# A causal mask added by VectorE while it takes the row maxima, instead of by TensorE

## The diff under test

TensorE no longer adds the mask: its matmul of an identity and a triangular tile, one per unit, is gone, and the last score matmul of the unit closes the accumulation. VectorE takes the maximum with one `tensor_tensor_reduce` per head and unit. It adds a mask tile in SBUF to the scores, writes the sums back over the scores in PSUM, and leaves the maximum in `rowmax`. The mask tile is 512 columns wide, zero except for the triangle in its last 128; a unit of w keys uses its last w columns. `bf16` identity and mask are gone from the setup, and unused helpers (`Step`, `pipelined`) are dropped.

```diff
-        identb = sb("identb", [P, P], bf16)
-        maskb = sb("maskb", [P, P], bf16)
+        causal_add = sb("causal_add", [P, SEQ], f32)
...
-            for m, v in ((ident, 0.0), (ident16, 0.0), (identb, 0.0), (maskb, 0.0), (halfneg, -0.5)):
+            for m, v in ((ident, 0.0), (ident16, 0.0), (causal_add, 0.0), (halfneg, -0.5)):
                 pool.memset(m[:, :], v).then_inc(consts_ready, 1)
...
-            pool.affine_select(out=maskb[:, :], in_=maskb[:, :], compare_op=ALU.is_ge, fill=NEG, base=0,
+            pool.affine_select(out=causal_add[:, SEQ - P:SEQ], in_=causal_add[:, SEQ - P:SEQ], compare_op=ALU.is_ge, fill=NEG, base=0,
                                pattern=[[-1, P]], channel_multiplier=1).then_inc(consts_ready, 1)
...
                 dve.wait_ge(a_done, u + 1)
+                if u == 0:
+                    dve.wait_ge(consts_ready, 7)
                 if j == 0:
                     wait(dve, nm_chain, 2 * n - 2)
-                dve.tensor_reduce(rowmax[:, n % 2, heads[0]:heads[-1] + 1, s],
-                                  PS[:, u % 2, 0:len(heads) * w].rearrange("p (i c) -> p i c", c=w),
-                                  AX.X, ALU.max).then_inc(a_read, 1)
+                for i, a in enumerate(heads):
+                    scored = PS[:, u % 2, w * i:w * i + w]
+                    last = dve.tensor_tensor_reduce(scored, scored, causal_add[:, SEQ - w:SEQ], 1.0, NEG, ALU.add, ALU.max,
+                                                    rowmax[:, n % 2, a, s:s + 1])
+                last.then_inc(a_read, 1)
...
                 for i, a in enumerate(heads):
-                    pe.matmul(PS[:, u % 2, w * i:w * i + w], q_stack(n)[0:STACK, a, P * s:P * s + P],
-                              k_stack(n)[0:STACK, a, 0:w], start=(i == 0), stop=False)
-                pe.matmul(PS[:, u % 2, 0:len(heads) * w].rearrange("p (i c) -> p i c", c=w)[:, :, w - P:w],
-                          identb[:, :], maskb[:, :].unsqueeze(1).to_broadcast([P, len(heads), P]),
-                          start=False, stop=True).then_inc(a_done, 1)
+                    last = pe.matmul(PS[:, u % 2, w * i:w * i + w], q_stack(n)[0:STACK, a, P * s:P * s + P],
+                                     k_stack(n)[0:STACK, a, 0:w], start=(i == 0), stop=(i == len(heads) - 1))
+                last.then_inc(a_done, 1)
```

More of the change, by code:

```diff
@@ L57, in nth @@
     return order.index(name) + 1
[L60 to L89, removed]
 def wait(eng, sem, value):
@@ L104, in wait_apart @@
     eng.sem_inc(tally, 1)
[L107 to L124, removed]
 def unrolled(n, stages):
@@ L493, in _ @@
         def _(pool):
-            for m, v in ((ident, 0.0), (ident16, 0.0), (identb, 0.0), (maskb, 0.0), (halfneg, -0.5)):
+            for m, v in ((ident, 0.0), (ident16, 0.0), (causal_add, 0.0), (halfneg, -0.5)):
                 pool.memset(m[:, :], v).then_inc(consts_ready, 1)
-            pool.wait_ge(consts_ready, 5)
-            for m in (ident, ident16, identb):
+            pool.wait_ge(consts_ready, 4)
+            for m in (ident, ident16):
                 pool.affine_select(out=m[:, :], in_=m[:, :], compare_op=ALU.not_equal, fill=1.0, base=0,
                                    pattern=[[-1, P]], channel_multiplier=1).then_inc(consts_ready, 1)
-            pool.affine_select(out=maskb[:, :], in_=maskb[:, :], compare_op=ALU.is_ge, fill=NEG, base=0,
+            pool.affine_select(out=causal_add[:, SEQ - P:SEQ], in_=causal_add[:, SEQ - P:SEQ], compare_op=ALU.is_ge, fill=NEG, base=0,
                                pattern=[[-1, P]], channel_multiplier=1).then_inc(consts_ready, 1)
-            pool.wait_ge(consts_ready, 9)
+            pool.wait_ge(consts_ready, 7)
             for n in range(3):
@@ L1090, in _ @@
             pe.matmul(bank(0), ones[:, :], wdkv_sb, start=True, stop=True).then_inc(setup_pe, 1)
-            pe.wait_ge(consts_ready, 9)
+            pe.wait_ge(consts_ready, 7)
             pe.wait_ge(heads_in, 32)
```

## What the kernel has to compute

```python
scores = jnp.einsum('bhsl,bhtl->bhst', q_lat, c)
scores = scores * (1.0 / np.sqrt(L).astype(np.float32))
mask = jnp.tril(jnp.ones((Sx, Sx), dtype=bool))
scores = jnp.where(mask, scores, -jnp.inf)
w = jax.nn.softmax(scores, axis=-1)
```

## Baseline

| | |
|---|---|
| time, median of 3 runs | 760.09 us (759.38 to 761.88) |
| profiled execution, its own time | 760.32 us |
| its span | 758.6 us |
| mean granted clock of TensorE, share of full | 0.973 |
| TensorE matmul (PE) busy | 675.1 us, 89% |
| TensorE weight load (PEld) busy | 326.1 us, 43% |
| VectorE (DVE) busy | 352.4 us, 46% |
| ScalarE (ACT) busy | 343.9 us, 45% |
| GpSimd (POOL) busy | 321.0 us, 42% |

### One profiled run, no edit

One profiled execution on the slowest core, in us unless ns is written; L12 is line 12 of the kernel. 1 busy time (PEld: TensorE's weight loads), 2 busy tenths in 40 slices (PEclk: granted clock), 3 DMA queues, 4 the chain that ended last, 5 costly groups with the idle time before them and its releaser, 6 DMA issues.

```text
span 758.6 us, 12334 instructions
## 1 busy us (share of the span) xinstructions
PE 675.1 (89%) x3900; PEld 326.1 (43%) x3900; DVE 352.4 (46%) x749; ACT 343.9 (45%) x509; POOL 321.0 (42%) x435
## 2 busy tenths in 40 slices
PE   5685788999989898878887899999999999999995
PEld 4554444454434343333333444444444444444442
DVE  3644596676666767338777121232123211322222
ACT  1344356656656556523444555126520654046511
POOL 3089766676673333444444233123322333123321
PEclk9788899999999999999999999999999999999999
DMA  7122653422233232029110000010000000010001
GB/s 156 46 71 68 167 126 92 118 75 86 71 86 99 73 97 60 2 88 356 56 56 1 0 0 1 14 42 0 0 0 29 28 0 0 14 41 0 0 0 55
DMA packets 55511, 43.14 MB, mean 57 GB/s; under 512 B 31088, under 2 KB 45488, under 8 KB 55472
## 3 DMA queue, kind: packets, MB, share of 16 engines
q1 hardware_dynamic: 52352, 36.35, 17.1%
q0 software_dynamic: 3120, 6.29, 2.7%
HBM read 26.77 MB, written 12.71 MB: 52 GB/s over the span
## 4 chain that ended last, share of the span: by engine, by line
PE 75%; DVE 9%; POOL 5%; issue 4%; ACT 3%; DMA 2%; SPq 1%; ACTq 0%; DVEq 0%; POOLq 0%
PE PS L1281 29%; PE PS L1318 15%; PE PS L1238 10%; PE PS L1263 4%; PE PS L1195 4%; PE PS L1143 3%; DVE rowmax L901 2%; PE PS L1212 2%; PE PS L1163 2%; POOL p_nw L523 2%; PE PS L1197 1%; PE PS L1221 1%; POOL REG_P L586 1%; PE PS L1132 1%; DVE small L988 1%
## 5 line engine op out<-in xcount | busy, mean ns | idle before, releaser
L1281 PE MATMUL PS<-REG_P,REG_W 128*128 (+1 forms) x1024 | 224.8, 382 | 2.1 <-ACT STK L743 2.0
L1281 PEld LDWEIGHTS PS<-REG_P,REG_W 128*128 (+1 forms) x1024 | 100.5, 98 | 123.7 <-issue 5.9
L690 ACT ACTIVATE REG_P<-PS,kscale 128x512 f32<-128x512 f32 x160 | 105.9, 687 | 89.9 <-PE PS L1212 40.7
L901 DVE TENSOR_REDUCE rowmax<-PS 128x1 f32<-128x512 f32 (+3 forms) x176 | 108.3, 628 | 68.9 <-PE PS L1197 68.8
L603 POOL TENSOR_TENSOR OT<-STK,OT 128x512 f32 x64 | 73.9, 1155 | 148.2 <-ACT OT L746 148.2
L1041 DVE SCALAR_TENSOR_TENSOR STK<-PS,sup,STK 128x512 f32<-128x512 f32 x64 | 48.1, 751 | 162.5 <-ACT STK L743 105.1
L1318 PE MATMUL PS<-REG_W,OT 128*128 128x512 f16 x512 | 111.2, 379 | 0.0
L547 POOL TENSOR_SCALAR_AFFINE_SELECT REG_P<-REG_P 128x256 f32<-128x256 f32 (+1 forms) x160 | 57.3, 361 | 97.4 <-ACT REG_P L690 97.4
L746 ACT ACTIVATE OT<-STK 128x512 f32 x64 | 40.3, 630 | 86.8 <-DVE STK L1041 86.8
L1195 PE MATMUL PS<-STK 96*128 96x512 f16 (+3 forms) x256 | 65.2, 306 | 14.1 <-DVE rowmax L901 10.6
L1318 PEld LDWEIGHTS PS<-REG_W,OT 128*128 128x128 f16 x512 | 50.1, 98 | 60.4
(11 more groups left out here) (149 smaller groups left out, 826.3 us busy)
## 6 DMA issues: line engine op xcount, KB each, us to landing
STK<-SX SPq DMA_DIRECT2D x48, 128.0 KB, 3.0
STK<-SK SPq DMA_DIRECT2D x48, 128.0 KB, 3.4
REG_W<-in_L_attn_x SPq DMA_DIRECT2D x16, 256.0 KB, 3.2
SX<-REG_W SPq DMA_DIRECT2D x16, 256.0 KB, 3.1
SK<-REG_W SPq DMA_DIRECT2D x16, 256.0 KB, 2.0
STK<-in_L_attn_x SPq DMA_DIRECT2D x16, 256.0 KB, 2.8
out_x<-WoT SPq DMA_DIRECT2D x16, 256.0 KB, 2.0
REG_W<-in_L_ffn_w_gate POOLq DMA_DIRECT2D x1, 2048.0 KB, 12.2
```

Source lines behind the costliest of these rows:

```text
L690: act.activation(prob[:, n % 2, k, :], bank(2 + v % 2), ACT.Exp, scale=kscale[:, 2:3])\
L901: dve.tensor_reduce(rowmax[:, n % 2, heads[0]:heads[-1] + 1, s], PS[:, u % 2, 0:len(heads) * w].rearrange("p (i c) -> p i c", c=w), AX.X, ...
L1281: last = pe.matmul(bank(2 * m + u), w_gu[:, m, k, bass.ds(i * P, P)], x2T[:, part * GROUPS + k, bass.ds(c * CHUNK, CHUNK)], start=(k == 0 ...
```

## A guess before measuring

It took TensorE to carry most of the attention chain, with VectorE's maxima where score units stand close. VectorE's added work less TensorE's return made net 1.0 us per group, 16 us in all, giving 776 us, range 757 to 800.

## On the chip

Slower: a run takes 1.3% more time than it did.

| | before | after |
|---|---|---|
| time, median of 4 runs each | 759.74 us | 771.27 us |
| ratio, 95% interval | | 1.013 (1.0099 to 1.016) |
| span of the profiled execution | 758.6 us | 770.0 us |
| mean granted clock of TensorE | 0.973 | 0.952 |

The changed kernel is slower by 1.3%, about 11.5 us. First the page of the changed kernel, its busy times and the granted clock of TensorE in 40 slices of the span (each digit in tenths, 9 for 90% or more).

A forecast was written before the change was run, and what follows sets the result against it.

The forecast's parts named there:

- the term that it rested on: Attention, units where the chain waits for VectorE: longer maxima add some 1.5 us per group, about 0.3 us more from two-head units.
- The step that failed: Attention stage, each group of four heads: VectorE's added waits less TensorE's return leave net 1.0 us, 16 us in all.
- TensorE gives back 0.8 us: Attention, elsewhere in each group: eleven mask matmuls removed, 0.85 us per group on the chain, at most 13.6 us over 16 groups.
- VectorE's term: VectorE's maxima, each group: eleven reductions of 6.9 us become sixteen two-input instructions of 9.5 us, 2.6 us more.
- The four-head unit, which was given 1.1 us more: First maxima of the four-head unit, where the chain already waits for VectorE: 1.1 us of the 2.6 us added per group.
- 13.0 us as the period of all 16 groups: Attention stage: repeats every 13.0 us, 16 times; VectorE busy 9.6 us of it before, about 12.2 us after.

## Review

### Why the prediction was right in its number and wrong in its reason

The forecast was 776 us, slower, with a range of 757 to 800 us; the kernel took 771.27 us, against 759.74 us before. The direction and the range held, but by luck. The mechanism did not: nearly all of the measured loss came from a term that the forecast did not have, while the term that it rested on was about nothing.

**The main cause.** The kernel lost its 11.5 us to TensorE's clock. In the profiled execution, in the last seven of 16 groups of heads, six stretches began in which the granted clock was 0.50 instead of 1.00; there were none in the kernel before. These seven groups took 103.06 us instead of 90.38 us, 12.7 us more, while the eight periods ahead of them took 122.96 us instead of 123.79 us. With idle matmuls added at TensorE's waits, and VectorE's work unchanged, the clock stayed at 1.00, the seven groups took 91.11 us, and the whole kernel 760.1 us, 0.9976 of the 761.84 us that the kernel before took beside it (0.9951 to 1.0002). So 11.95 of the 12.7 us came back with the clock, and 0.7 us are left at full clock.

**The step that failed.** The prediction said that VectorE's longer maxima add 1.8 us per group where TensorE waits for them, that TensorE gives back 0.8 us, and that a net 1.0 us in each of 16 groups makes 16 us. At full clock, the period of a group (from the end of one group's maxima to the end of the next group's) of the changed kernel was 13.05 us against 13.00 us, and 16.17 us against 16.27 us in the early groups. The net was about nothing. The two halves run alone show what made it up: without the mask matmuls and with the old reductions a full-clock period was 12.43 us, 0.57 us less; with the mask matmuls kept and VectorE's new instructions it was 13.67 us, 0.67 us more. In the early groups these were 0.40 us less and 0.36 us more. The whole direct price was thus little over a third of the 1.8 us forecast at most, and TensorE's gain covered it.

**Why VectorE's term was too large.** The prediction priced the new instruction by a neighbour, a scalar-tensor-tensor of 0.742 us at 512 columns, with 0.097 us less for each 128 columns fewer, which gave 9.5 us per group against 6.9 us for the old reductions. The new instruction took 0.678, 0.567, 0.455 and 0.324 us at 512, 384, 256 and 128 columns, 4 x 2.024 = 8.1 us per group. Consecutive instructions also overlap: at 128 columns they started 0.25 us apart, as in the four-head unit of one group of the changed kernel:

```profile
246.23 0.33 DVE L852 CUSTOM_DVE_ANT_0 PS<-PS,causal_add 128x128 f32<-128x128 f32 x1
...
246.48 0.33 DVE L852 CUSTOM_DVE_ANT_0 PS<-PS,causal_add 128x128 f32<-128x128 f32 x1
...
246.98 0.14 DVE L852 DVE_READ_ACCUMULATOR2_ANT rowmax<- 128x1 f32 x1
```

VectorE's busy time rose by 1.04 us per group, not by 2.6 us. The four-head unit, which was given 1.1 us more, ran from 246.02 to 247.12 us, 1.10 us against 0.69 us: 0.4 us more.

The prediction also took 13.0 us as the period of all 16 groups, and worked out from 44.28 busy us in 60 that VectorE is busy 9.6 of 13.0 us, 12.2 us after the change. Those 60 us lie among the early groups, whose period was 16.27 us. In a late group VectorE was busy 8.91 of 13.00 us before and 10.10 of 13.05 us after, so it had more idle time to take up the added work than the prediction gave it.

**What the prediction left out.** It had no term for TensorE's clock, which was 1.00 all through the late groups of the kernel before. It counted the mask matmuls as a cost alone. With them gone, and the old reductions back on VectorE (which then leave out the mask), three half-clock stretches began in the last seven groups; a group with one took 14.09 us against 12.43 us without, so a stretch took back 1.66 us where a group had won 0.57 us. That kernel came out at 758.76 us, only 0.5% below the kernel before. With VectorE's new instructions and the mask matmuls kept, one stretch began; with both halves of the change, six. The one-stretch kernel took 768.72 us, 0.9% more than the kernel before: there the direct price, which TensorE's gain no longer covers, costs most of the time. Undoing the change for the four-head unit alone brought the six to three and the time to 765.62 us, a ratio of 1.0038 (1.001 to 1.0067). So it took both halves to bring the six stretches that make up the changed kernel's loss; VectorE's half alone costs 6.9 us, most of it by its direct price.

**What stays open.** Why the clock falls in one group and holds in the next, with the same instructions. The waits do not settle it: in the changed kernel the longest wait for VectorE was 0.82 us in each of the seven late groups, the one that kept its clock among them; with VectorE's half alone it was 0.76 us in each, and the clock fell in one; with TensorE's half alone it was 0.59 to 0.63 us, and the clock fell in three. TensorE's listed busy time in 3.00 us at the start of a group does not settle it either: it was 1.87 us in the kernel before, where the clock held, 1.70 us without the mask matmuls, where it fell in three groups of seven, 1.37 us with VectorE's half alone, where it fell in one, and 1.22 us in the one late group of the changed kernel that kept its clock. The kernel with TensorE's half alone was not run with idle matmuls at its waits; that every late group would then take 12.43 us is not shown.

### What to carry to other kernels

Where TensorE waits on another engine many times in a row, compare the granted clock of that stretch before and after, not only the busy times: here a change with no net cost at full clock lost 1.3% through the clock alone, and taking matmuls away from TensorE was part of the cause. Seven idle matmuls per group, put ahead of the waits into a free PSUM bank, brought the time back to that of the kernel before, and no further. Price a new instruction on VectorE by its start-to-start distance, since the listed durations of a row of instructions overlap (0.33 us listed, 0.25 us apart).

### What the runs showed of the hardware that was not expected

The clock fell without any long idle time: the waits just ahead of the fall at 248.9 us were 0.37 and 0.82 us, with matmuls between them, and the clock then stayed at 0.50 until 255.5 us although TensorE was listed busy 5.68 of 6.00 us. The Trainium skill describes this kind of thing in "TensorE: Matmul & The Clock Gate", section "A second HAM failure mode: psum-queue depth-cycling": TensorE idles briefly between groups of matmuls, often enough that its clock swings between the two levels. The traces agree, with six such falls in seven groups, and add that the same waits can also leave the clock at full: the group ahead of this fall had waits of 0.54, 0.82 and 0.60 us and kept it.

The maximum with its added tile, read from PSUM and SBUF and written back to PSUM, cost VectorE hardly more at 512 columns than the plain reduction: 678 against 656 ns, plus a 140 ns read of the accumulator that overlaps the next instruction. Much of the extra cost sat in the units that had one reduction for several heads, 0.4 us of the 1.04 us per group in the four-head unit.
